# The delta layer of a four-layer kernel: round reordered, norms a round later, two batches in one product

## What was changed

Two batches share each product in levels 1 to 5. Their block triangular matrices are laid over one another, M of one batch and the transpose of the other's in one tile (M_both), and the blocks of the two that a level needs are gathered with a strided access into 128 columns. So Y is one product for two batches, and so is X; the transposes stay as many. VectorE adds the product to the state (before: ScalarE copied it), which GpSimd resets to the identity each round. Level 6 takes products of 64 columns. The pieces of the round are split and reordered: square, copy, root, kh, kk, MnT, M and W0 go by single batches or halves, all attention products stand ahead of the levels, z of batches 2 and 3 between and behind the halves of level 6, and statistics and norms of x1 a round later (two marks: the round before last). The queue of loads and stores of x follows this. The diff, cut:

```diff
+        PAIRS = GB // 2
+        four_slots = [P, PAIRS * 4 * P]
+        qkT[0], XZ[0], S[0] = lay(W_at[1], [("qkT0", [P, GB, 3, P], F32), ("XZ0", four_slots, F32), ("S0", [P, GB, 2, P], F32)], W_at[2])
+        *L, MnT, M_both, Z_both, mask_both, a_first = lay(W_at[2], [(f"L{i}", [P, PAIRS, P], F32) for i in range(1, LEVELS)] + [
+            ("MnT", wide_tile, F32), ("M_both", [P, PAIRS, P], F32), ("Z_both", [P, PAIRS, P], F32), ("mask_both", [P, LEVELS, P], F32), ("a_first", wide_tile, F32)], W_at[3])
+        L = [None] + L
...
+        kk_halves = [p[:, 0:2 * P].rearrange("p (s n) -> p s n", s=2) for p in (p_small, p_tr[0])]
+        X_A, X_B, Z_B, Z_A = range(4)
+        def state(g, h):
+            return XZ[g][:, h * 4 * P:(h + 1) * 4 * P].rearrange("p (y n) -> p y n", n=P)
+        def from_two(tile, at, i):
+            b = 2 ** i
+            two = tile[:, at:at + 2 * (P + b)].rearrange("p (z r) -> p z r", r=P + b)[:, :, 0:P]
+            return two.rearrange("p z (n y b) -> p n z y b", y=2, b=b)[:, :, :, 0, :]
+        def inverse_T(g, s):
+            return state(g, s // 2)[:, X_B if s % 2 else Z_A, :]
+        def X_of(g, h, i):
+            return from_two(XZ[g][:, :], (4 * h + X_A) * P, i)
+        def T_ps_of(h, i):
+            return from_two((p_small, p_tr[0])[h][:, :], 0, i)
+        def in_two(bank, i):
+            return bank.rearrange("p (n z b) -> p n z b", z=2, b=2 ** i)
+        def every_second(columns, z):
+            return columns.rearrange("p (n z) -> p n z", z=2)[:, :, z]
+        Y_ps_of = [p_wide[:, 0:P], p_tr[1][:, 0:P]]
+        X_ps_of = [p[:, 0:P] for p in p_pair]
+        last_ps_of = [p[:, 0:P].rearrange("p (y n) -> p y n", y=2) for p in p_pair]
+        p_ab_row = p_tr[0][0:2, :].rearrange("p (s n) -> p s n", s=GB)
+        p_ab_parts = p_tr[0][0:LO_ROW + 2, :].rearrange("p (s n) -> p s n", s=GB)
         p_a0 = p_tr[1][:, 0:GB]
+        p_ab = p_tr[0][:, 0:2 * GB].rearrange("p (s z) -> p s z", z=2)
...
+        ORDER = order("""
+            bv.0' xT.0 xT.1 KS.0' proj.0 stats.0'' stats.1'' stats.2'' sq.0 copy.0 U.0' xT.2 proj.1 norm.0'' stats.3'' norm.1'' sq.1 copy.1 PT.0' xT.3 norm.2'' norm.3''
+            S.0' O.0' ab.0 root.0 proj.2 sq.2 copy.2 ogT.0' decay.0 kh.0
+            proj.3 sq.3 root.1 qkT.0 qkT.1 copy.3 attn.0' A.0 kh.1 kk.0 attn.1' MnT.0 qkT.2 qkT.3 qkA.0 z.0' M.0 W0.0 attn.2' z.1' kk.1 attn.3' MnT.1 M.1 W0.1
+            T.1.0 Y.1.0 T.1.1 Y.1.1 X.1.0 X.1.1
+            T.2.0 Y.2.0 T.2.1 Y.2.1 X.2.0 X.2.1
+            T.3.0 Y.3.0 T.3.1 Y.3.1 X.3.0 X.3.1
+            T.4.0 Y.4.0 T.4.1 Y.4.1 X.4.0 X.4.1
+            T.5.0 Y.5.0 T.5.1 Y.5.1 X.5.0 X.5.1
+            T.6.0 Y.6.0 T.6.1 Y.6.1 inverse.0 z.2' inverse.1 z.3'""")
...
+        MORE["kh", 1, 0] = [("bv", 0, 0)]
+        for i in range(2):
+            MORE["X", (i + 2, 0), 0] = [("stats", i, 1)]
+            MORE["X", (i + 2, 1), 0] += [("norm", i, 1)]
+        MORE["z", 3, 1] = [("stats", 2, 1), ("stats", 3, 1), ("norm", 2, 1), ("norm", 3, 1)]
...
+            def preparation(*rounds, order=ORDER):
+                for what, i, behind in order:
+                    if what in pieces and behind < len(rounds):
+                        pieces[what](*rounds[behind], i)
+            preparation((0, 0))
+            preparation((0, 1), (0, 0))
             with eng.Fori(1, CHUNKS - 1) as c:
-                preparation(c, 0, (c - 1, 1))
-                preparation(c, 1, (c, 0))
-            preparation(CHUNKS - 1, 0, (CHUNKS - 2, 1))
-            preparation(CHUNKS - 1, 1, (CHUNKS - 1, 0), ORDER_LAST)
+                preparation((c, 0), (c - 1, 1), (c - 1, 0))
+                preparation((c, 1), (c, 0), (c - 1, 1))
+            preparation((CHUNKS - 1, 0), (CHUNKS - 2, 1), (CHUNKS - 2, 0))
+            preparation((CHUNKS - 1, 1), (CHUNKS - 1, 0), (CHUNKS - 2, 1), order=ORDER_LAST)
...
+            for i in range(1, LEVELS):
+                nc.gpsimd.memset(L[i][:, :, :], 0.0).then_inc(s_["w_ident"], 1)
             pool.wait_ge(s_["filled"], FILLED)
-            def decay(c, g, _):
-                n = GROUPS * c + g
-                pool.wait_ge(s_["floor_done"], n + 1)
-                nc.gpsimd.tensor_tensor(rn[:, :], ss_floor[:, :], minus_half[:, :], ALU.pow).then_inc(s_["rn_done"], 1)
-                pool.wait_ge(s_["rn_done"], 2 * n + 1)
+            def root(c, g, h):
+                n = GROUPS * c + g
+                half = slice(2 * h, 2 * h + 2)
+                pool.wait_ge(s_["floor_done"], 2 * n + h + 1)
+                nc.gpsimd.tensor_tensor(rn[:, half], ss_floor[:, half], minus_half[:, half], ALU.pow).then_inc(s_["rn_done"], 1)
+            def identity(c, g, h):
+                n = GROUPS * c + g
+                if h == 0:
+                    if not isinstance(n, int) or n > 1:
+                        wait_apart(pool, s_["Y_ps"], 2 * (LEVELS - 1) * (n - 1), (s_["filled"], FILLED))
+                    for h in range(PAIRS):
+                        nc.gpsimd.tensor_copy(state(g, h)[:, X_A:X_B + 1, :], ident4[:, 0:2, :]).then_inc(s_["x_ident"], 1)
+            def kh(c, g, h):
+                n = GROUPS * c + g
+                half = slice(2 * h, 2 * h + 2)
+                pool.wait_ge(s_["rn_done"], 4 * n + 2 * h + 1)
                 pool.wait_ge(s_["ab_done"], n + 1)
-                nc.gpsimd.tensor_tensor(rnb[:, :], rn[:, :], ab[:, :, 1], ALU.mult).then_inc(s_["rn_done"], 1)
-            def qkT_(c, g, _):
+                nc.gpsimd.tensor_tensor(rnb[:, half], rn[:, half], ab[:, half, 1], ALU.mult).then_inc(s_["rn_done"], 1)
+            def qkA_(c, g, _):
...
+            def square(c, g, s):
...
+            def copy_(c, g, s):
...
+            def T(c, g, at):
+                i, h = at
+                act.wait_ge(s_["Z_ps"], 2 * ((LEVELS - 1) * (GROUPS * c + g) + i - 1) + h + 1)
+                if i < LEVELS - 1:
+                    nc.scalar.activation(in_two(Z_both[:, h, :], i), T_ps_of(h, i), ACT.Copy).then_inc(s_["Z_done"], 1)
+                else:
+                    nc.scalar.activation(state(g, h)[:, Z_B:Z_A + 1, :], kk_halves[h], ACT.Copy).then_inc(s_["Z_done"], 1)
...
+            def root(c, g, h):
+                n = GROUPS * c + g
+                half = slice(2 * h, 2 * h + 2)
+                dve.wait_ge(s_["sq_done"], GB * n + 2 * h + 2)
+                nc.vector.tensor_scalar(ss_floor[:, half], ss[:, half], 1e-24, None, ALU.max).then_inc(s_["floor_done"], 1)
...
+            def kh(c, g, h):
+                n = GROUPS * c + g
+                half = slice(2 * h, 2 * h + 2)
+                dve.wait_ge(s_["proj_done"], GB * n + 2 * h + 2)
+                dve.wait_ge(s_["rn_done"], 4 * n + 2 * h + 2)
+                k = qkv[:, half, P:2 * P]
+                nc.vector.tensor_tensor(kb[:, half, :], k, rnb[:, half].unsqueeze(2).to_broadcast([P, 2, P]), ALU.mult).then_inc(s_["kbv_done"], 1)
+                nc.vector.tensor_tensor(khat[g][:, half, :], k, rn[:, half].unsqueeze(2).to_broadcast([P, 2, P]), ALU.mult).then_inc(s_["kbv_done"], 1)
...
+            def MnT_(c, g, h):
+                n = GROUPS * c + g
+                two = slice(2 * h, 2 * h + 2)
+                dve.wait_ge(s_["kk_ps"], 2 * n + h + 1)
+                if isinstance(c, int) and (c, g, h) == (0, 0, 0):
+                    dve.wait_ge(s_["mask_f32_done"], 1)
+                    dve.wait_ge(s_["mask_ps"], 1)
+                    nc.vector.tensor_tensor(mask_both[:, 0:4, :], mask_f32[:, 0:4, :], pair4[0], ALU.add)
+                    nc.vector.tensor_tensor(mask_both[:, 4:, :], mask_f32[:, 4:, :], pair4[1][:, 0:LEVELS - 4, :], ALU.add).then_inc(s_["mask_done"], 1)
+                if h == 0:
+                    dve.wait_ge(s_["x_ident"], PAIRS * n + PAIRS)
                 dve.wait_ge(s_["scan_done"], 2 * n + 1)
-                nc.vector.scalar_tensor_tensor(MnT[:, :, :], tr4[0], -1.0, DT[g][:, :, :], ALU.mult, ALU.mult).then_inc(s_["MnT_done"], 1)
...
+            mask_bits = mask_both[:, :, :].bitcast(I32)
+            def X0(c, g, h):
+                n = GROUPS * c + g
+                if isinstance(c, int) and (c, g, h) == (0, 0, 0):
+                    dve.wait_ge(s_["mask_done"], 1)
+                    dve.wait_ge(s_["w_ident"], LEVELS - 1)
+                wait_apart(dve, s_["MnT_done"], 2 * n + h + 1, settled)
+                nc.vector.copy_predicated(every_second(state(g, h)[:, X_B, :], 1), every_second(mask_bits[:, 0, :], 1), every_second(MnT[:, 2 * h + 1, :], 1))
+                wait_apart(dve, s_["M_ps"], 2 * n + h + 1, settled)
+                nc.vector.copy_predicated(every_second(state(g, h)[:, X_A, :], 0), every_second(mask_bits[:, 0, :], 0),
+                                          every_second(Y_ps_of[h], 0)).then_inc(s_["W0_done"], 1)
+                nc.vector.tensor_tensor(M_both[:, h, :], X_ps_of[h], MnT[:, 2 * h, :], ALU.add).then_inc(s_["M_both_done"], 1)
+            def Y(c, g, at):
+                i, h = at
```

(157 more changed lines are left out.)

118 lines of the change are left out of this document (33 added, 85 removed).

## What the kernel has to compute

```python
def _L0_attn_ref(x, Wq, bq, Wk, bk, Wv, bv, Wa, ba, Wb, bb, Wg, bg, Wo, bo):
    q = x @ Wq + bq
    kr = x @ Wk + bk
    k = kr / jnp.maximum(jnp.linalg.norm(kr, axis=-1, keepdims=True), 1e-12)
    v = x @ Wv + bv
    alpha, beta, gate = sigmoid(x @ Wa + ba), sigmoid(x @ Wb + bb), sigmoid(x @ Wg + bg)
    def step(S, inp):
        q_t, k_t, v_t, a_t, b_t, g_t = inp
        Sk = jnp.einsum('bij,bj->bi', S, k_t)
        S_new = a * (S - b * (Sk[:, :, None] * k_t[:, None, :])) + b * (v_t[:, :, None] * k_t[:, None, :])
        o = jnp.einsum('bi,bij->bj', q_t, S_new) * g_t
        return (S_new, o)
    _, outs = jax.lax.scan(step, S0, seq)
    return jnp.swapaxes(outs, 0, 1) @ Wo + bo

x = _layernorm(x + _L0_attn_ref(x, ...))            # x1, the delta layer: what the change touches
x = _layernorm(x + _L0_ffn_ref(x, ...))             # quantised MLP, 3 blocks
x = _layernorm(x + _L1_attn_ref(x, ...))            # its output is zero before Wo: a layernorm of x
x = _layernorm(x + _L1_ffn_ref(x, ...))             # low-rank MLP
```

## Baseline

| | us |
|---|---|
| median of 3 runs | 2560.75 (2558.83 to 2562.72) |
| profiled execution, its span | 2561.38, 2559.6 |
| busy in the span: TensorE, VectorE, ScalarE, GpSimd | 2474.7, 1629.2, 1260.3, 662.0 |
| first and last transpose of the delta layer's input (L720) | 8.6, 759.4 |
| attention products of one batch between two levels (345.82 to 346.60) | 0.78 |
| masked copy on VectorE, 128 x 512 and 128 x 256 (L615, L621) | 0.73, 0.45 |
| ScalarE's copy, 128 x 256 (L520, L526) | 0.38 |
| idle of TensorE in one round ahead of L771, L771, L893, L802, L815 | 0.59, 0.25, 0.68, 0.19, 0.30 |
| first level and last level of one round: start of L802, start of the next round's L720 | 390.52, 407.79 |

### One profiled run, no edit

How to read it: one execution, slowest core, us unless ns; L and a number is a source line. 1 busy time by engine, 2 the same in 40 slices (tenths; PEclk the granted TensorE clock), 3 DMA queues, 4 the chain that set the end, 5 groups by cost and what they waited for, 6 DMA issues and landing times.

```text
span 2559.6 us, 38378 instructions
## 1 busy us (share of the span) xinstructions
PE 2474.7 (97%) x13080; PEld 2036.3 (80%) x13080; DVE 1629.2 (64%) x2842; ACT 1260.3 (49%) x2417; POOL 662.0 (26%) x1027
## 2 busy tenths in 40 slices
PE   6999999999998899999999999999999999999998
PEld 5878877877887788888888888888888888888886
DVE  2556556546657666667676676766667676766666
ACT  3444444444444534343534344343444477777775
POOL 2122222322312012111121211112111115555555
PEclk8999999999998999999999999999999999999999
DMA  5111210210224002010020200202011132233322
GB/s 129 50 67 33 98 66 33 98 66 33 91 90 153 1 1 99 1 66 33 16 82 0 98 0 28 70 16 82 0 66 62 42 139 99 98 98 106 123 98 66
DMA packets 100656, 166.31 MB, mean 65 GB/s; under 512 B 18356, under 2 KB 21428, under 8 KB 100468
## 3 DMA queue, kind: packets, MB, share of 16 engines
q1 hardware_dynamic: 96560, 163.69, 19.0%
q10 hardware_dynamic: 4036, 1.84, 0.3%
HBM read 115.18 MB, written 50.33 MB: 65 GB/s over the span
## 4 chain that ended last, share of the span: by engine, by line
PE 64%; DVE 1%; POOL 1%; issue 0%; ACT 0%; POOLq 0%; DVEq 0%
PE quant_bank L1312 7%; PE quant_bank L1314 7%; PE quant_bank L1313 7%; PE quant_bank L1702 6%; PE quant_bank L1704 5%; PE quant_bank L1703 5%; PE quant_bank L1339 5%; PE quant_bank L1340 5%; PE quant_bank L1341 5%; PE quant_bank L1329 3%; PE quant_bank L1358 2%; PE quant_bank L1360 2%; PE quant_bank L1359 2%; PE quant_bank L1370 1%; PE quant_bank L1719 1%; PE quant_bank L1301 1%
## 5 line engine op out<-in xcount | busy, mean ns | idle before, releaser
L1181 ACT ACTIVATE quant_g_hi<-quant_bank,kept_beta,kept_gamma 128x512 fp32r<-128x512 f32 x192 | 150.4, 783 | 395.8 <-PE quant_bank L1329 395.7
L1153 POOL TENSOR_SCALAR quant_var<-quant_mv 128x1 f32<-128x1 f32 x256 | 56.7, 222 | 1006.6 <-DVE quant_mv L1228 1006.6
L1312 PE MATMUL quant_bank<-kept_W_hi,quant_h_hi 128*128 128x512 f32 x768 | 305.6, 398 | 0.3 <-DVE quant_h_lo L1217 0.3
L1313 PE MATMUL quant_bank<-kept_W_lo,quant_h_hi 128*128 128x512 f32 x768 | 303.7, 395 | 0.0
L1314 PE MATMUL quant_bank<-kept_W_hi,quant_h_lo 128*128 128x512 f32 x768 | 303.6, 395 | 0.0
L1226 DVE BATCH_NORM_STATS2 quant_stats<-quant_bank 128x6 f32<-128x512 f32 x192 | 134.0, 698 | 196.4 <-PE quant_bank L1314 196.4
L1667 DVE TENSOR_TENSOR mlp_g_lo<-quant_bank,mlp_g_hi 128x512 fp32r<-128x512 f32 x256 | 176.4, 689 | 105.9 <-ACT quant_bank L1604 105.7
L1603 ACT ACTIVATE mlp_g_hi<-quant_bank,mlp_b 128x512 fp32r<-128x512 f32 x256 | 177.1, 692 | 70.9 <-PE quant_bank L1704 63.8
L1339 PE MATMUL quant_bank<-quant_g_hi,kept_W_hi 128*128 128x512 f32 x512 | 205.3, 401 | 0.0
L1340 PE MATMUL quant_bank<-quant_g_hi,kept_W_lo 128*128 128x512 f32 x512 | 202.6, 396 | 0.0
L1341 PE MATMUL quant_bank<-quant_g_lo,kept_W_hi 128*128 128x512 f32 x512 | 202.5, 396 | 0.0
(11 more groups left out here) (236 smaller groups left out, 6140.4 us busy)
## 6 DMA issues: line engine op xcount, KB each, us to landing
delta_x_in<-L_attn_x_d SPq DMA_DIRECT2D x16, 1024.0 KB, 6.3
delta_x_res<-L_attn_x_d SPq DMA_DIRECT2D x16, 1024.0 KB, 7.5
x_d<-delta_z SPq DMA_DIRECT2D x16, 1024.0 KB, 5.1
kept_x_in<-x_d SPq DMA_DIRECT2D x16, 1024.0 KB, 5.4
quant_y<-x_d SPq DMA_DIRECT2D x16, 1024.0 KB, 5.1
x_d<-quant_y SPq DMA_DIRECT2D x16, 1024.0 KB, 4.5
mlp_x_in<-x_d SPq DMA_DIRECT2D x16, 1024.0 KB, 10.5
mlp_x_res<-x_d SPq DMA_DIRECT2D x16, 1024.0 KB, 6.7
```

What stands on the lines that cost most here:

```text
L1181: nc.scalar.activation(g_hi[m][:, k, :], tr[k][:, :], ACT.Gelu, bias=beta[:, b, k:k + 1], scale=gamma[:, b, k:k + 1])
L1312: mm(out, x_hi, W_hi[2 * b][:, k, :], start=False, stop=False, skip_group_check=True)
L1313: mm(out, x_hi, W_lo[2 * b][:, k, :], start=False, stop=False, skip_group_check=True)
```

## Timing with the edit

The kernel now needs 2.5% less time.

The changed kernel takes 2495.62 us (median of 4 runs, 2494.1 to 2498.79), the kernel before 2561.19 us beside it: ratio 0.9746, 95% interval 0.973 to 0.9763. That is 66 us less, where the prediction had 51 us less.

What follows compares the result with a forecast made beforehand. TensorE was taken to bound the delta rounds, and the hand-over chain the changed levels. Sixteen rounds of 3.3 us less are 53 us, some 3 us of start come back: 2510 us, range 2475 to 2545.

Steps and rivals of the forecast that it cites:

- The chain sets the level, about 2.05 us: In the inverse's six levels: hand-overs, not TensorE's work, set a level, 2.05 us for 2.62 us; six take about 12.3 us.
- the net term with the two attention products outside: Per round: six levels from 17.3 to 12.3 us, two attention products paid outside at 1.6 us, 3.4 us less.
- The reordering counts as nought: Ahead of the levels: some 2 us of TensorE's waits to fill, but more hand-overs and VectorE work; counted as nought.
- Some 3 us of start come back: At the kernel's start: the doubled masks take back some 3 us of the 53 us gained in sixteen rounds.
- The way to end slower: VectorE delays TensorE 3 us a round before levels, strided additions keep levels 2.6 us: 1.5 us more a round, 2585 us; slower 0.09.

## Afterwards

### Why the prediction was right, and where its steps missed

The forecast was 2510 us, 51 us less, in a range of 2475 to 2545 us; measured were 2495.6 us, 66 us less. The time lies in the range, but two steps missed, in opposite directions.

**The main cause.** A round of the delta layer went from 48.64 to 43.17 us, 5.47 us less. About half of that, 2.8 us, came in the six levels: two batches share each product, so that a hand-over from TensorE to VectorE (the signal that VectorE may start on a result) stands behind one product instead of two. With the second product put back ahead of each hand-over in the levels the kernel took 2540.3 us, 45 us more, and the six levels 15.72 us, as much as six plain levels of the old kernel (6 x 2.62 us). These 45 us hold the added work and its place: with such products behind the hand-overs the kernel took 2516.9 us, only 21 us more. The copies, half as wide as before, stayed in both runs, so what their width is worth was not isolated. The other half, 2.7 us a round, is the order of the round, which fills waits outside the levels and keeps VectorE free inside them.

The parts do not simply add up, for the order is also the condition. With z, statistics and norms put back between the new levels the kernel took 2613.5 us. With the pieces ahead of the levels in nearly their old order, but all attention products still there, it took 2572.9 us. Both are slower than the 2560 us before the change. About 16 us of the gain is lost again behind the last regular round.

**"The chain sets the level, about 2.05 us": right.** It is 2.06 us. With the removed products put back behind the hand-overs, where they only add work to TensorE, the kernel took 2516.9 us; 4.6 us of products cost 1.45 us a round. The first and the last level were sized too low, 2.45 and 2.25 us (the first waits for the start values of the second pair), so the six take 12.92 us, not 12.3 us, and the net term with the two attention products outside is 17.27 - 12.92 - 1.56 = 2.8 us, not 3.4 us.

**"The reordering counts as nought": wrong, and the largest miss upward.** The rest of the round went from 31.37 us with two attention products to 30.25 us with four: 2.7 us of waits filled, some 40 us in fifteen rounds. The prediction charged the two products 1.6 us and set 2 us of waits against more hand-overs; of new waits the trace shows one of some 0.3 us a round, at the start of the second pair's first level, which the sum of the levels already holds. With these two products moved back between the levels the kernel took 12.5 us more, 2508.1 us, since ahead of the levels they cost only 0.3 us.

**"Some 3 us of start come back": wrong.** At the start nothing came back: the 83.5 us gained up to the last input transpose are a little more than fifteen rounds of 5.47 us. What comes back is in the last round and the tail, 15.8 us (93.4 to 109.2 us from the last input transpose to the first MLP product). The prediction had no term for it. Norms a round later mean a store a round later, and SyncE's queue held the weights' rows behind that store and the residual load after it. With the rows' load put first the kernel took 2489.1 us, 6.5 us less, 5.2 us of them in this stretch. The remaining 10.6 us were not isolated; VectorE's late norms and a lower granted clock (0.87 for 0.93 before) are the candidates.

**The way to end slower: did not happen.** It had VectorE hold up TensorE by 3 us a round ahead of the levels, and the strided additions take as long as the wide copies. VectorE is 7 us busier in the same 60 us (43.03 for 35.78 us), but TensorE is busy 58.53 us for 57.27 us. The strided additions take 0.29 us, no more than the masked copy of the same width (0.30 us), where ScalarE's wide copy took 0.38 us. By its own terms its price was also put too low: levels of 2.6 us, 1.6 us of products outside and 3 us of waits make 15.6 + 1.6 + 3 = 20.2 us for 17.3 us, 2.9 us a round and about 2607 us, not 1.5 us and 2585 us. What VectorE can't bear is other work inside the levels: 2.1 us of it there made a level of 2.06 us one of 3.71 us.

In sum: predicted 16 x 3.3 - 3 = 50 us; found 83.5 us up to the last input transpose, less 15.8 us. That the total came within 16 us of the forecast is in part luck: some 40 us of filled waits and most of the 16 us of loss at the end were not in the sum, and they have opposite signs.

### What to carry to other kernels

In a chain that goes back and forth between two engines, count the work ahead of each hand-over: four added products of 0.22 us made a level 0.50 us longer when they stood ahead of the hand-overs, and 0.28 us behind them. Before other work is left on an engine that a change moves into the chain, look at what it does between its two links; here z, statistics and norms there, 2.1 us in one level, turned a gain of 66 us into a loss of 53 us. A piece moved to a later round takes its store with it, and everything that waits behind the store in the same queue.

### What the runs showed of the hardware

VectorE's masked copy took longer while GpSimd worked, although no semaphore ties the two. Timeline of the kernel after:

```profile
346.95 0.29 DVE L704 COPY_PREDICATED delta_XZ<-delta_mask_both,delta_MnT 128x64 f32<-128x64 int32 x1
...
347.69 2.37 POOL L494 TENSOR_TENSOR delta_qkA<-delta_qkT,delta_A 128x1024 f32<-128x1024 f32 x1 [2.52 <-ACT delta_qkT L584]
...
349.12 1.10 DVE L704 COPY_PREDICATED delta_XZ<-delta_mask_both,delta_MnT 128x64 f32<-128x64 int32 x1
...
350.42 0.33 PE L923 MATMUL delta_p_tr<-kept_ident,delta_XZ 128*128 128x128 f32 x1 [0.29 <-DVE delta_XZ L706]
```

The same masked copy, with mask and data in SBUF, takes 0.29 us while GpSimd rests and 1.10 us when GpSimd's product runs; it ends at 350.22, 0.16 us after GpSimd's at 350.06, and TensorE waits 0.29 us for what follows it. Over the whole trace, the 16 such copies that started during a product of GpSimd took 0.83 to 1.27 us, the other 16 0.29 to 0.30 us. The level's masked copies, with only the mask in SBUF and the data in PSUM, never took more than 0.31 us, not even the 19 of them that started during a product of GpSimd. The Trainium skill, "SBUF — State Buffer", section "Who interferes with whom", has a VectorE operation with two inputs in SBUF and a GpSimd operation that reads SBUF block each other, the second until the first is finished; the trace agrees, with an end 0.16 us behind the other's.

The granted clock fell in runs where TensorE had short waits in every round: 0.86 with 51.63 us busy of 60 (z and norms in the levels), 0.97 with 54.51 us (nearly the old order ahead of the levels), and 1.00 with 58.53 us (the changed kernel). The busy time of a stretch alone does not tell it: with z and norms in the levels the stretch from 460 to 520 us was granted 0.99 with 50.19 us busy. A fraction such as 0.86 is a mean over 2.4 GHz and 1.2 GHz parts of the stretch; in that run the clock was 0.50, which is 1.2 GHz, from 308 to 324 us and again from 414 to 430 us, and 1.00 from 325 to 413 us. So in that run the waits cost more than their own length: a round at full clock was 5.9 us longer, all rounds on average 8.7 us.
